# Convolution phases and the gated product turned by DMA instead of by TensorE, with new orders of work

## The chip, the cores and the metric

One Trainium2 chip, all 8 cores, one launch. Every core runs the same program on its own 16 samples (512 of 4096 rows) and reads the same weights. The time is that of the slowest core, in microseconds. Two runs of the kernel before took 159.3 and 157.44, median 158.37. The profile is of one more execution, on its slowest core (core 4).

## The reference

Four layers are added to the running `x` (128 samples, 32 channels, 512 columns). Each has a per-sample part ("cond") and then a row-wise part ("ffn"), and `x = x + ffn(cond(x))`:

```
# layers 0, 2, 3: a small network on the condition mixes 8 kernels into one 32x32 matrix per sample
att = softmax(mlp(embedding));  agg_w = einsum('bk,koi->boi', att, weight)
out = einsum('boi,bih->boh', agg_w, x) + agg_b[:, :, None]
# layer 1: a grouped convolution of 9 taps along the 512 columns
out = conv_general_dilated(x, weight, padding=4, groups=4) + ctx[:, :, None] + bias
# ffn of layers 0, 1, 3: dense 512x512 in fp32, plus routed low-rank experts
base = x @ W_base.T + b;  out = base + (x @ A * route_w) @ B
# ffn of layer 2: quantised gate, up and down products, inner width 1376
q, s = quant_act(rmsnorm(x));  h = silu(q @ Wgq.T * s * wsg) * (q @ Wuq.T * s * wsu)
q2, s2 = quant_act(h)          # scale by the row's largest, round to integers up to 127
out = (q2 @ Wdq.T) * s2 * wsd
```

## The kernel before

A core's 512 rows are four tiles (t = 0 to 3) of 128 rows, kept in `x` ([128 rows, 4, 512]). A tile holds 4 samples (`SPT`) of 32 channels (`CH`). Tiles go through layers 0, 1, 2, 3 in turn, and different tiles are in different layers at the same time. Each engine has its program written out as a list of calls, one instruction group each (`base(0, 1, 2)` is layer 0, tile 1, quarter 2 of the dense product); an engine does its calls strictly in that order, and semaphores hold a call until its inputs are there. SyncE (SP) only issues DMAs; a wait in its list holds every DMA behind it.

Three streams share the first 85 us. The fp32 weights come in 16 pieces and are split in a high and a low part (`split_high` on ScalarE, `split_low` on VectorE or GpSimd). The gate, up and down weights come in 15 groups; each is scanned, scaled, rounded, turned by TensorE (`turn_weights`) and kept as bf16 (`keep_weights`). And layers 0 and 1 run on the tiles. `load_piece` and `load_group` wait until an earlier user of the slot is done. The first `gate` needs all 15 groups; the scales of the weights go through HBM (`scales_to_dram`, `scales_to_rows`).

**The convolution** (layer 1) works on phases: the 512 columns are 128 places j times 4 phases q (`PH`), and a matrix product over (phase, channel) on the partitions does the taps. To get there, the kernel before turns a tile twice on TensorE: `turn_x` (line 1629) makes four fp32 transposes of the strided columns into bank X2, `phases` (line 719, ScalarE) copies the bank to SBUF, `turn_phases` (line 1637) makes four more, and `phases_high` (line 725) and `phases_low` (line 1203) split what is in the bank. `convolve` follows (9 passes), then `convolved` and `turn_convolved` turn it back. The bias of layer 1 is added to `x` by GpSimd (`add_bias`, line 497) after `turn_x` has read it. `residual` (line 1199) on VectorE writes `x` at the end of layers 0, 1 and 3.

**The gated product** (layer 2): per tile there are 4 chunks of gate and up (line 1728), scaled on VectorE (`gate_scaled`, `up_scaled`), `silu` on ScalarE and `gated` on GpSimd; `largest` and `product_scale` (VectorE) find the row's scale. `round_product` (line 763, ScalarE, three pieces) rounds by adding a large constant. `turn_product` (line 1753) makes 11 bf16 transposes of the integers in banks G, U, G; `quantised_product` (lines 774 and 776, ScalarE, four copies) brings them back as bf16 to `q2_t`; `down` (line 1763) is 11 passes in three parts; `down_scaled` and `add_down` end the layer. Layer 3's `cond_turned` (lines 1605, 1612) follows.

## Time and profile before

| | |
|---|---|
| runs shown | 157.44 and 159.3 us, median 158.37 |
| profiled execution | 158.81 us; span of its slowest core 157.1 us |
| spans of the 8 cores | 149.7 to 157.1 us |
| TensorE busy | 147.4 us, 94% of the span, 938 matrix passes |
| VectorE, ScalarE, GpSimd busy | 113.7, 103.3, 72.5 us |
| DMA | 19.39 MB, nearly all before 80 us |

Matrix passes overlap in the records: a pass's bar includes the time in which it drains, so the time it holds the engine is read from its start to the start of the next pass. Idle time of an engine that is not the bound costs nothing. A DMA issue on SyncE is a bar of its own, and its landing comes later.

### The profile page before, as it was taken

How to read it: one execution, taken by the hardware profiler on the slowest of the kernel's cores; microseconds unless marked ns; L12 is line 12 of the kernel's file. 1: busy time of each engine (PE TensorE's matmuls, PEld its weight loads, DVE VectorE, ACT ScalarE, POOL GpSimd, SP SyncE). 2: the span in 40 equal slices, each digit the busy share in tenths (PEclk: the TensorE clock that was granted, in tenths of full speed). 3: DMA queues.
4: the chain of work that ended last, by engine and by line, in shares of the span. 5: the costliest groups of instructions: out<-in, count | busy, mean ns of one | idle time of the engine just before them, and what ended most of it. 6: DMA issues, size and time to landing. Idle time of an engine off the chain costs nothing.

```text
span 157.1 us, 3036 instructions; the slowest of 8 cores (149.7 to 157.1 us)
## 1 busy us (share of the span) xinstructions
PE 147.4 (94%) x938; PEld 111.0 (71%) x938; DVE 113.7 (72%) x382; ACT 103.3 (66%) x230; POOL 72.5 (46%) x85
## 2 busy tenths in 40 slices
PE   4999999998999994999999999999999999899992
PEld 1788797986777772988786677655676474667892
DVE  2055877996799944894676999979998987466462
ACT  2497324879899885549899845992484994951220
POOL 5005046558628463811099694129434548324300
PEclk9999699999999998589999999999999999999999
DMA  5895985879996879870284000000000000010103
GB/s 114 170 296 154 328 282 165 201 208 298 333 297 209 177 144 293 272 248 23 11 260 160 2 0 4 0 2 0 4 0 0 0 0 4 0 69 0 71 0 134
DMA packets 11673, 19.39 MB, mean 123 GB/s; under 512 B 1799, under 2 KB 4169, under 8 KB 11657
## 3 DMA queue, kind: packets, MB, share of 16 engines
q1 hardware_dynamic: 11287, 19.02, 42.5%
q10 hardware_dynamic: 370, 0.17, 0.7%
q8 instruction: 8, 0.13, 0.3%
q14 instruction: 8, 0.07, 0.1%
HBM read 18.13 MB, written 1.06 MB: 122 GB/s over the span
## 4 chain that ended last, share of the span: by engine, by line
PE 68%; DMA 12%; DVE 7%; ACT 4%; issue 3%; SPq 2%; POOL 1%; DVEq 0%; POOLq 0%
DMA x<-in_x 7%; PE X L1612 6%; PE G L1728 6%; DMA gu<-in_w 6%; PE U L1728 5%; PE X L1507 4%; PE YA L311 3%; PE YB L311 3%; PE YA L313 3%; PE YA L312 3%; PE X L1763 3%; PE YB L312 3%; PE YB L313 3%; PE HB L1672 3%; PE X L1621 2%
## 5 line engine op out<-in xcount | busy, mean ns | idle before, releaser
L497 POOL TENSOR_TENSOR x<-x,bias 128x512 f32<-128x512 f32 x12 | 15.3, 1283 | 11.4 <-PE X L1612 7.5
L515 POOL TENSOR_TENSOR late<-gu 128x344 f32<-128x344 f32 x16 | 14.6, 925 | 11.1 <-ACT gu L757 7.7
L1612 PE MATMUL X<-bd,x 128*128 128x128 f32 x64 | 10.9, 323 | 1.5 <-DMA x<-in_x 1.5
L757 ACT ACTIVATE gu<-gu,s 128x344 f32<-128x344 f32 x16 | 9.1, 579 | 5.0 <-DVE gu L1249 4.7
L1612 PEld LDWEIGHTS X<-bd,x 128*128 128x128 f32 x64 | 9.2, 222 | 4.3 <-DMA x<-in_x 2.3
L1728 PE MATMUL G<-wgu,q_t 128*128 128x344 bf16 x64 | 12.0, 310 | 0.2 <-DVE gu L1249 0.2
L1728 PE MATMUL U<-wgu,q_t 128*128 128x344 bf16 x64 | 12.0, 309 | 0.0
L311 PE MATMUL YB<-w_both,c_hi 128*128 128x512 f32 (+1 forms) x24 | 10.9, 455 | 0.0
L311 PE MATMUL YA<-w_both,c_hi 128*128 128x512 f32 x24 | 10.9, 454 | 0.0
L469 POOL TENSOR_SCALAR late<-late,winv 128x512 f32<-128x512 f32 (+1 forms) x7 | 4.8, 680 | 12.4 <-DVE winv L1020 12.4
L1763 PE MATMUL X<-wd,q_t 128*128 128x512 bf16 (+1 forms) x44 | 10.5, 379 | 0.0
L312 PE MATMUL YB<-w_both,c_hi 128*128 128x512 f32 (+1 forms) x24 | 9.5, 395 | 0.0
L313 PE MATMUL YA<-w_both,c_lo 128*128 128x512 f32 x24 | 9.5, 394 | 0.0
L763 ACT ACTIVATE late<-late,s2inv 128x512 f32<-128x512 f32 (+1 forms) x12 | 7.4, 668 | 3.1 <-DVE s2inv L1273 3.1
L312 PE MATMUL YA<-w_both,c_hi 128*128 128x512 f32 x24 | 9.4, 393 | 0.0
L1249 DVE TENSOR_TENSOR gu<-G,wgu_s 128x344 f32<-128x344 f32 x16 | 8.2, 513 | 1.7 <-PE G L1728 1.1
L1672 PE MATMUL HB<-w_both,c_hi 128*128 128x272 f32 (+1 forms) x48 | 8.7, 303 | 0.7 <-DVE hwt_lo L1191 0.7
L313 PE MATMUL YB<-w_both,c_lo 128*128 128x512 f32 (+1 forms) x24 | 9.3, 387 | 0.0
L695 ACT ACTIVATE small<-HB 128x136 f32<-128x136 f32 (+1 forms) x12 | 3.4, 287 | 8.5 <-PE HB L1676 8.5
L1728 PEld LDWEIGHTS G<-wgu,q_t 128*128 128x128 bf16 x64 | 5.5, 98 | 4.9 <-issue 2.2
L1260 DVE TENSOR_REDUCE am<-late 128x1 f32<-128x344 f32 x16 | 8.0, 504 | 1.3 <-POOL late L515 1.3
L1728 PEld LDWEIGHTS U<-wgu,q_t 128*128 128x128 bf16 x64 | 6.0, 98 | 4.0 <-issue 0.9
(273 smaller groups left out, 450.3 us busy)
## 6 DMA issues: line engine op xcount, KB each, us to landing
late<-in_wgu SPq DMA_DIRECT2D x12, 256.0 KB, 5.3
wgu_s<-in_wgu SPq DMA_DIRECT2D x7, 256.0 KB, 6.6
wgu_s<-scales SPq DMA_DIRECT2D x4, 344.0 KB, 5.4
gu<-in_w SPq DMA_DIRECT2D x4, 324.0 KB, 8.2
x<-in_x SPq DMA_DIRECT2D x4, 256.0 KB, 7.9
late<-in_wd SPq DMA_DIRECT2D x4, 256.0 KB, 6.0
bias<-in_bias SPq DMA_DIRECT2D x3, 256.0 KB, 9.5
wgu_s<-in_wd SPq DMA_DIRECT2D x3, 256.0 KB, 6.8
```

The costliest lines, as they stand in the source:

```text
L311: nc.tensor.matmul(out, lh, rh, start=start, stop=False, **kw)
L312: nc.tensor.matmul(out, lh, rl, start=False, stop=False, **kw)
L313: return nc.tensor.matmul(out, ll, rh, start=False, stop=stop, **kw)
L497: g.tensor_tensor(x[:, t, :], x[:, t, :], bias[l][:, :], ALU.add).then_inc(xb_ok[l], 1)
L515: g.tensor_tensor(hh[t % 2][:, c * ICH:(c + 1) * ICH], gu[:, c % 2, 1, :], gu[:, c % 2, 0, :], ALU.mult).then_inc(h_ok, 1)
L757: s.activation(v, v, ACT.Silu, scale=s1[t][:, :]).then_inc(silu_ok, 1)
L1249: v.tensor_tensor(gu[:, c % 2, 0, :], bank["G"][:, 0:ICH], wgu_s[:, c * ICH:(c + 1) * ICH], ALU.mult).then_inc(g_ok, 1)
L1260: v.tensor_reduce(am4[:, t, c:c + 1], hh[t % 2][:, c * ICH:(c + 1) * ICH], axis=AX.X, op=ALU.max, apply_absolute_value=True).then_inc(am_o ...
L1612: last = mm(condbank[l][:, k * P:(k + 1) * P], x[:, t, k * P:(k + 1) * P], bd[l][:, t, :], start=False, stop=(k == KH - 1))
L1672: mm(hb[:, 0:2 * n].rearrange("p (a n) -> p a n", a=2), hi[:, k, :], w_both[l][:, :, k, H:], start=(k == 0), stop=False)
L1728: last = mm(bank[b][:, 0:ICH], q_t[t % 2][:, k, :], wgu[:, k, at:at + ICH], start=(k == 0), stop=(k == KH - 1))
L1763: last = mm(bank["X3"][:, :], q2_t[0:w, c, :], wd[0:w, c, :], start=(c == 0), stop=(c == IK - 1))
```

## The change

**Phases.** `residual` of layer 0 writes its result in phase order to `xq` (the SBUF that was `xt`) and no longer to `x`. `send_phases(t)` on SyncE then issues 16 copies from SBUF to SBUF (one per phase and sample: 32 partitions, 512 bytes each) to `xraw`, which lies in the space of `bias3`. `phases_high` and `phases_low` read `xraw`. GpSimd's `add_bias(1, t)` reads `xq` and writes `x`. `turn_x`, `phases` and `turn_phases` are gone.

**Product.** `round_product` has two pieces, 640 and 736 columns. `product_integers` on GpSimd takes the constant off and writes bf16 rows `q2_rows`; `send_product` on SyncE issues one transposing DMA per piece to `q2_t`; `down` waits for its landing and has two parts (5 and 6 passes). `turn_product` and `quantised_product` are gone.

**Orders.** All five lists are reordered. Their core follows (the full lists are long; what the text speaks of is here).

```diff
+SPLITS = (0, 5, 11)
-        xt = conv_work[:, 0, :].rearrange("p (s r c) -> p s r c", s=SPT, r=PH)
+        xq = conv_work[:, 0, :].rearrange("p (q j) -> p q j", q=PH)
+        xraw = bias[3][:, :].rearrange("p (s j) -> p s j", s=SPT)
+            def send_phases(t):
+                after(sp, x_ok[0], t)
+                after(sp, xp_hi_ok, t - 1)
+                after(sp, xp_lo_ok, t - 1)
+                for q in range(PH):
+                    for s in range(SPT):
+                        sp.dma_start(xraw[q * CH:(q + 1) * CH, s, :],
+                                     xq[s * CH:(s + 1) * CH, q, :]).then_inc(in_phases[t], 16)
+            def send_product(k, t):
+                a, b = SPLITS[k], SPLITS[k + 1]
+                if t == 0:
+                    sp.wait_ge(tail_ok, 1)
+                after(sp, r2b_ok, t, 2, k + 1)
+                after(sp, dn_mm, t - 1)
+                sp.dma_start_transpose(q2_t[:, a:b, :], q2_rows[:, a * P:b * P]).then_inc(in_q2[k], 16)
+            def product_integers(k, t):
+                a, b = SPLITS[k] * P, min(SPLITS[k + 1] * P, INNER)
+                after(pool, r2_ok, t, 2, k + 1)
+                if t:
+                    pool.wait_ge(in_q2[k], 16 * t)
+                else:
+                    pool.wait_ge(w_lo_ok, PIECES)
+                g.tensor_scalar(q2_rows[:, a:b], hh[t % 2][:, a:b], -MAGIC, None, ALU.add).then_inc(r2b_ok, 1)
             def phases_high(t):
-                after(act, t1b_mm, t)
+                act.wait_ge(in_phases[t], 16 * PH * SPT)
...
             def residual(l, t):
                 after(dve, xb_ok[l], t)
+                if l == 0:
+                    if t:
+                        after(dve, xb_ok[1], t - 1)
+                        dve.wait_ge(in_phases[t - 1], 16 * PH * SPT)
+                    after(dve, y_mm[0], t)
+                    v.tensor_tensor(xq.rearrange("p q j -> p j q"), ybank(0, t)[:, :].rearrange("p (j q) -> p j q", q=PH),
+                                    x[:, t, :].rearrange("p (j q) -> p j q", q=PH), ALU.add).then_inc(x_ok[0], 1)
+                    return
...
             def down(k, t, free=None):
-                after(pe, q2t_ok, t, 4, (1, 2, 4)[k])
+                pe.wait_ge(in_q2[k], 16 * (t + 1))
```

SyncE's new list, in its order: networks, group 0, pieces 0 to 2, group 1, pieces 3 and 4, context, x 0, groups 2 and 3, row 0, piece 5, group 4, row 1, x 1, kernels, group 5, piece 6, group 6, pieces 7 and 8, x 2, piece 9, **phases 0**, groups 7 to 9, pieces 10 and 11, group 10, piece 12, **phases 1**, group 11, piece 13, router, group 12, map, x 3, groups 13 and 14, **phases 2**, pieces 14 and 15, row 2, the scales, **phases 3**, product (0, 0), row 3, product (1, 0), then the other six products and the stores. Before, x 0 came right after piece 0, and x 3 after group 12.

TensorE's new list, cut around the removed calls:

```diff
+            turn_weights(6, 0)
+            turn_weights(6, 1)
             convolve(0, free=(xp_lo_ok, 0))       # before: ahead of turn_weights(5, 0) and experts(0, 1)
...
+            turn_weights(9, 0)
+            turn_weights(9, 1)
+            convolve(1, free=(cz_ok, 0))          # before: ahead of turn_weights(9, 0) and base(1, 0, 1)
...
             cond_turned(0, 3, free=(c_lo_ok[1], 1))   # experts(1, 0) now behind it
...
             gate(0, 0, free=None)                 # base(1, 2, 1) and cond_rows(1) now behind it
             up(0, 0, free=None)
...
             gate(0, 1, free=(g_ok, 0, NCH, 4))
+            convolve(3, free=(cz_ok, 2))          # before: behind up(0, 0)
...
             up(3, 3, free=(u_ok, 3, NCH, 3))
             base(3, 1, 0)
             down(0, 2, free=(x3s_ok, 1))
             down(1, 2)
+            base(3, 0, 1)
             hidden_logits(3, 1, free=(hwt_lo_ok[3], 0))
+            base(3, 0, 2)
+            base(3, 0, 3)
+            cond_turned(3, 2, free=(c_lo_ok[3], 1))
+            base(3, 1, 1)
             experts(3, 0)
+            turn_hidden(3, 1, free=(rt[3], 1, RT3, 3))
+            base(3, 1, 2)
+            hidden_logits(3, 2, free=(hwt_lo_ok[3], 1))
             down(0, 3, free=(x3s_ok, 2))
             down(1, 3)
```

On GpSimd `product_integers(0, 0)` and `(1, 0)` stand ahead of `gated(1, 1)`; on ScalarE `phases_high(3)` stands ahead of `silu(3, 0)`; on VectorE `split_low(0)` stands right behind `attention_shares`.

## Rows read from the trace of the kernel before

**Rows 1.** The page, part 1: busy time, share and count per engine.

```profile
PE 147.4 (94%) x938; PEld 111.0 (71%) x938; DVE 113.7 (72%) x382; ACT 103.3 (66%) x230; POOL 72.5 (46%) x85
```

**Rows 2.** Table by stage: stretch, length, busy time (count) per engine, clock, DMA share, GB/s.

```profile
21.00:65.00 44.00, 40.54 (x272) 32.94 (x272) 34.96 (x120) 32.63 (x73) 25.87 (x28) 0.96 0.87 245
65.00:85.00 20.00, 20.00 (x127) 15.98 (x125) 13.78 (x50) 16.99 (x43) 8.54 (x9) 0.92 0.52 154
85.00:119.00 34.00, 34.00 (x215) 23.21 (x214) 30.86 (x91) 23.63 (x49) 19.62 (x23) 1.00 0.01 1
```

**Rows 3.** TensorE in time, 28 to 36 us: start, length, line, tiles, shape, count.

```profile
28.69 0.40 PE L312 MATMUL YB<-w_both,c_hi 128*128 128x512 f32 x1
28.92 0.40 PE L313 MATMUL YB<-w_both,c_lo 128*128 128x512 f32 x1
29.16 0.64 PE L1629 MATMUL X<-ident,x 128*128 128x128 f32 x4
29.63 0.39 PE L1493 MATMUL U<-ident_b,wgu_s 128*128 128x128 bf16 x4
...
32.37 0.60 PE L1637 MATMUL X<-ident,conv_work 128*128 128x128 f32 x4
```

**Rows 4.** The same near 100 us, at the product's transposes.

```profile
100.45 0.39 PE L1753 MATMUL G<-ident_b,late 128*128 128x128 bf16 x4
100.67 0.39 PE L1753 MATMUL U<-ident_b,late 128*128 128x128 bf16 x4
```

**Rows 5.** Table of two lines alone: ScalarE busy time (count) of 719, then 774.

```profile
0.00:157.10 157.10, 2.48 (x4) 0.97 0.44 123
...
0.00:157.10 157.10, 5.96 (x12) 0.97 0.44 123
```

**Rows 6.** SyncE's queue in time: start, length, line, tiles, DMAs issued.

```profile
13.40 0.91 SPq L354 DMA_DIRECT2D late<-in_wgu  x2
...
53.61 1.48 SPq L354 DMA_DIRECT2D late<-in_wd  x2
...
78.71 1.00 SPq L369 DMA_DIRECT2D wd_s<-scales  x1
```

**Rows 7.** DMA issues by tile: count, KB each, median us to landing.

```profile
x<-in_x SPq DMA_DIRECT2D x4, 256.0 KB, 7.9
...
wgu_s<-scales SPq DMA_DIRECT2D x4, 344.0 KB, 5.4
...
out<-x SPq DMA_DIRECT2D x2, 128.0 KB, 1.8
...
q_t<-in_w SPq DMA_DIRECT2D x1, 328.0 KB, 10.9
```

**Rows 8.** VectorE, then TensorE in time: first residual, first two convolutions.

```profile
27.78 0.69 DVE L1199 TENSOR_TENSOR x<-YA,x 128x512 f32<-128x512 f32 x1
...
37.55 0.48 PE L311 MATMUL X<-xp_hi,conv_hi 128*128 128x512 f32 x1
...
50.79 0.44 PE L311 MATMUL X<-xp_hi,conv_hi 128*128 128x512 f32 x1
```

**Rows 9.** The chain of waits near 52 us: start, length, what.

```profile
52.30 10.40 DMA x<-in_x
```

**Rows 10.** TensorE in time: first gate product, then the last tile's products.

```profile
85.12 0.75 PE L1728 MATMUL G<-wgu,q_t 128*128 128x344 bf16 x4
...
125.91 0.50 PE L1605 MATMUL X<-bias_in,ones 40*128 40x512 f32 x1
...
127.91 0.75 PE L1728 MATMUL U<-wgu,q_t 128*128 128x344 bf16 x4
...
136.46 2.54 PE L1763 MATMUL X<-wd,q_t 128*128 128x512 bf16 x11
```

**Rows 11.** ScalarE in time: rounding of the last tile's product.

```profile
133.73 1.82 ACT L763 ACTIVATE late<-late,s2inv 128x512 f32<-128x512 f32 x3 [1.79 <-DVE s2inv L1273]
```

**Rows 12.** GpSimd by line: a one-operand pass over 512 columns (busy, mean ns).

```profile
L469 POOL TENSOR_SCALAR late<-late,winv 128x512 f32<-128x512 f32 x6 | 4.2, 698 | 12.4 <-DVE winv L1020 12.4
```

More of the change, by code:

```diff
@@ L1621, in cond_rows @@
                 mm(bank["X1"][:, :], bd[2][:, t, :], x[:, t, :], start=True, stop=True).then_inc(cond_mm[2], 1)
-            def turn_x(t, free):
-                after(pe, x_ok[0], t)
-                freed(free)
-                rows = x[:, t, :].rearrange("p (j q) -> p q j", q=PH)
-                for q in range(PH):
-                    last = tr(bank["X2"][:, q * P:(q + 1) * P], rows[:, q, :], ident[:, :])
-                last.then_inc(t1_mm, 1)
-            def turn_phases(t, free):
-                after(pe, xt_ok, t)
-                freed(free)
-                for q in range(SPT):
-                    last = tr(bank["X2"][:, q * NJ:(q + 1) * NJ], xt[:, q, :, :].rearrange("p q c -> p (q c)"),
-                              ident[:, :])
-                last.then_inc(t1b_mm, 1)
             def convolve(t, free):
@@ L1934, in _ @@
             cond_rows(3, free=(qt_ok, 2))
+            gate(2, 2, free=(g_ok, 2, NCH, 2))
             up(2, 2, free=(u_ok, 2, NCH, 2))
-            base(3, 0, 0)
-            gate(2, 2, free=(g_ok, 2, NCH, 2))
-            hidden_logits(3, 0, free=(hwt_lo_ok[1], 3))
+            cond_turned(3, 0, free=(cz_ok, 3))
             gate(3, 2, free=(g_ok, 2, NCH, 3))
             up(3, 2, free=(u_ok, 2, NCH, 3))
-            base(3, 0, 1)
-            turn_product(0, 1, free=(g_ok, 2, NCH, 4))
+            down(0, 1, free=(x3s_ok, 0))
@@ L1953, in _ @@
+            hidden_logits(3, 0, free=(hwt_lo_ok[1], 3))
+            gate(1, 3, free=(g_ok, 3, NCH, 1))
+            base(3, 0, 0)
             up(1, 3, free=(u_ok, 3, NCH, 1))
+            cond_turned(3, 1, free=(c_lo_ok[3], 0))
             gate(2, 3, free=(g_ok, 3, NCH, 2))
             up(2, 3, free=(u_ok, 3, NCH, 2))
-            cond_turned(3, 1, free=(c_lo_ok[3], 0))
+            turn_hidden(3, 0, free=(rt[3], 0, RT3, 3))
             gate(3, 3, free=(g_ok, 3, NCH, 3))
             up(3, 3, free=(u_ok, 3, NCH, 3))
-            base(3, 0, 3)
```

693 lines of the change are left out of this document (319 added, 374 removed).

## The prediction

> **What bounds the kernel now.** I read the busy times first: TensorE is busy for 147.4 us, 94% of the span, the others for 46 to 72% [rows 1]. An average can hide stages, so the table by stage comes next: TensorE is busy 40.5 of 44.0 us from 21 to 65 us, 20.0 of 20.0 from 65 to 85, and 34.0 of 34.0 from 85 to 119 [rows 2]. So from 65 us on each pass that leaves TensorE's list should give its time back. The 3.5 idle us before 65 belong to loads: the chain of waits runs there through the load of tile 3's `x`, issued at 52.30 us and landed 10.40 us later [rows 9]. SyncE's queue is the second thing to watch, since the change puts its work there. The third is the distance between a tile's last gate and up products and its `down`.
>
> **What TensorE no longer does.** A pass holds the engine from its start to the next start. The four fp32 transposes of `turn_x` hold it from 29.16 to 29.63, 0.47 us; those of `turn_phases` have a bar 0.04 shorter (0.60 against 0.64), so 0.43 [rows 3]. Over four tiles that is 3.6 us. Four transposes of the product take 0.22 us (100.45 to 100.67), the group of three in proportion 0.16 [rows 4]: 0.60 per tile, 2.4 in all. Sum 6.0 us. That is the most the change can give directly.
>
> **The other engines.** ScalarE loses `phases` (2.48 us) and line 774's copies (5.96) [rows 5]. That is off the bound, so I count nothing for it; it could give up to 1 us in the last tile. GpSimd gets eight passes. A one-operand pass over 512 columns takes 0.70 us [rows 12], so 640 columns cost 0.87 and 736 1.0: 7.5 us on an engine that is 46% busy [rows 1]. `gated(1, 1)` and the scaling of later chunks on VectorE queue behind the first two; what hides them is that GpSimd has nothing else due there, and without that cover each would add 0.9 to 1.0 us to the gate chain. The strided reads of `residual` and `add_bias` I cost like the straight ones (0.69 us a pass [rows 8]), at nothing more. If they were twice as slow, 0.7 us per tile would sit on the way to the copies. The zeroing of 32 columns at the start is hidden by the wait for the first loads.
>
> **Convolution 0.** The copies now stand in SyncE's queue. Two issues take 0.91 us, 0.47 for one with its gap; with many transfers outstanding two took 1.48, 0.76 for one [rows 6]. No copy inside SBUF is in this trace. I take 0.47, as each copy is small and no load is issued between them, so the rings empty; 0.76 stays as the bad end. 16 issues: 7.5 us (12 at worst). Landing: the nearest row is a 128 KB store, 1.8 us on idle rings, the other end is 7.9 us of a load among loads [rows 7]; I take 2.4, nearer to the idle case. The residual of tile 0 ends at 28.5 [rows 8]. So: 28.5 + 7.5 + 2.4 = 38.4, plus the high part on ScalarE (0.62, as 2.48 for four [rows 5]) and the low part on VectorE (0.69): 39.7. TensorE came to this convolution at 37.55 [rows 8]. In the new order it has 0.9 less before it, and `experts(0, 1)` (three passes 0.23 apart [rows 3], 0.7) and four `turn_weights` (0.9) more: 38.2. It waits 1.5 us, and all of its list waits behind.
>
> **Convolution 1.** Behind the first 16 copies SyncE has 11 load issues (5.2 us), from 36.0 to 41.2, past the 39.7 at which tile 0's buffers are free. Then 7.5 + 2.4 + 1.3: ready at 52.4. TensorE: 50.79 [rows 8], less 1.8, plus a base part (0.7) and two `turn_weights` (0.4), plus the 1.5 of wait: 51.6. It waits 0.8.
>
> **Loads.** 32 copies stand ahead of tile 3's `x`. From 48.7 there are nine more issues, so it is issued at 52.9, 0.6 later than before, though the list ahead was 15 us longer: before, the queue stood waiting for slots. With the median landing of 7.9 us [rows 7] it lands at 60.8, with the old 10.4 [rows 9] at 63.3, against 62.7 before. TensorE would be there at about 60. `experts(1, 0)` (0.7) is now behind this point, which has to be taken off. So the first stage gives 62.7 - 60.8 - 0.7 = 1.2 us, with ends of -1.3 and 2.0, and not the 2.7 us of removed transposes. The later load of tile 0's `x` costs half a microsecond at most and is inside this, as the stage is set by the last load.
>
> **Convolutions 2 and 3.** Tile 2's copies are issued from about 57 to 64.5 and ready at 68; TensorE reaches them behind three groups of weights at about 70: nothing. Tile 3's stand behind the scales, whose last issue ends at 79.7 [rows 6]. Shifted by the 1.2 gained they are ready at 78.5 + 7.5 + 2.4 + 1.3 = 89.7. TensorE gets to `gate(0, 0)` at 85.12 [rows 10] less 1.2, 0.9 and about 1.5 moved behind it, and then has some 8.5 us ahead of this convolution: 90. They meet. I take a wait of 0.5 (0 to 3). On ScalarE `silu(3, 0)` stands behind `phases_high(3)`: a late landing stops the gate chain too. The transposes gone give 0.9 here.
>
> **The product.** For tile 3: from `up(3, 3)` at 127.91 [rows 10] to its rounding at 133.73 [rows 11] is 5.8 us. The rounding takes 0.85 for 640 columns (1.82 for three pieces), GpSimd 0.87. So a transposing DMA is issued 7.5 us behind `up(3, 3)`. Between `up(3, 3)` and `down` (136.46) lie 8.55 us; less two tiles' transposes (1.2), plus four base parts (2.8) and a `cond_turned` (2.0 with a gate product, 125.91 to 127.91, so 1.4 alone) [rows 10] makes 11.5. An added logits product I leave out against waits inside the old stretch. That leaves 4.0 us for issue and landing; the other tiles have 0.3 to 1.2 more by the same count. The second piece comes 1.0 us later and five `down` passes cover as much. No transposing DMA is in the trace. From below: 0.47 + 1.8; from above 0.76 + 10.9, the slowest load [rows 7]. I take 3.0, near the stores, as both sides are in SBUF and the rings are empty after 85 us (DMA share 0.01 [rows 2]). So no wait, and 2.4 us are gained.
>
> The Trainium skill speaks both ways. "DMA: Bandwidth & Descriptors", section "Latency and other measured facts", gives transposing DMAs 261 GB/s or more; 160 KB would move in an estimated 0.6 us. "VectorE: DVE Perf Modes", section "The three transpose paths", gives 1.309 us for one 128x128 block by DMA. Five blocks would be an estimated 6.5 us and six 7.9; it is weighed as a rival below. No row here shows either.
>
> **Sum.** 1.2 (first stage) + 0.9 - 0.5 (tile 3's phases) + 2.4 (product) = 4.0. The profiled execution took 158.8 us for a span of 157.1; it becomes 154.8. The median of the runs shown is 0.4 lower: **154.4 us**.
>
> **Rivals.**
> *The copies arrive late.* If they land after 5.4 us, as the broadcast of the scales did on a nearly empty queue [rows 7], convolution 0 waits 3.0 longer. The second 16 start 1.5 later, so convolution 1 is 4.5 late in all; the loads behind move along. The 4.0 are gone: 158.5. Slower issues do the same (0.29 us more on each is 4.6 per 16). For it: 64 issues on a queue on which loads depend. Against: they run on rings that drain meanwhile.
>
> *The transposing DMA is slower than its cover, and the kernel is slower than before.* Each of the four `down` waits by what exceeds 4.0 us; the cover does not grow, since what TensorE has ahead of `down` is fixed by its list. At 6.4 us it is 4 x 2.4 = 9.6: 164. At 11.7 it would be 185. It costs 2% against before from 5.8 us on. For it: its buffers are single, so the two pieces and the next tile follow each other on one queue. Against: in the trace small transfers on idle rings land in 2 us. By the figure that the Trainium skill's "VectorE: DVE Perf Modes" gives for a block, the first pieces alone would add an estimated 4 x 2.5 (+ issue) and give 165 to 167, and far more if the second piece queues behind the first.
>
> *Nothing waits.* Issues of 0.35 us and quick landings: all 6.0 us come back, and the wait for tile 3's `x` shrinks too: 151.5. Against: the first stage is set by loads in either kernel.
>
> **Chances.** Forecast 0.48 (its own range 152 to 156.5, with 0.06 of it above 155.2), late copies 0.23, slow transposing DMA 0.24, nothing waits 0.05. A measurement of this kernel can tell 2% from no change, so the lines are at 155.2 and 161.5: faster 0.47, within 2% 0.29, slower 0.24. The range of 8 in 10 goes from 150.5, the end at which all ends are good, to 165, which takes in the slow DMA at moderate size and leaves out its long tail.
>
> **What would show it.** Right: 862 TensorE passes instead of 938; TensorE still over 90% busy; 16 issues in 7 to 8 us; waits below 2 us ahead of convolutions 0 and 1; `down` never waiting for a DMA; the saving mostly behind 65 us. Wrong: SyncE's issues near 0.8 us; a wait for the copies above 3 us, or for `x` of tile 3 beyond 63 us; a transposing DMA over 4 us from issue to landing with TensorE idle ahead of `down`, or GpSimd standing at `product_integers` with `gated` behind it. A lower granted clock in a stretch where TensorE stands waiting would make any of these dearer.

## The result, and the profile after

The changed kernel takes 180.7 us (median of 11 runs), the kernel before 158.0 beside it (10 runs): ratio 1.148, 95% interval 1.142 to 1.154. It is 23 us slower, where 4 us less was forecast. The profiled execution took 180.2 us, its spans 172.5 to 178.5 us. Ratios leave disturbed executions out; where a run below has no ratio, too few were left.

The page of the changed kernel, its busy times and its chain (shares of the span by engine, then by line):

```profile
PE 149.5 (84%) x858; PEld 109.5 (61%) x862; DVE 120.7 (68%) x383; ACT 96.1 (54%) x206; POOL 89.0 (50%) x93
...
PE 35%; SPq 19%; DMA 15%; DVE 11%; issue 10%; POOL 6%; ACT 3%; DVEq 0%; POOLq 0%
SPq L341 15%; DMA wgu_s<-in_wgu 4%; POOL wslot L569 4%; DMA late<-in_wgu 4%; PE X L1638 3%; PE X L1760 3%; DMA q_t<-wslot 3%; DMA bias<-conv_work 3%; PE X L1533 3%; SPq L371 2%; PE YA L316 2%; PE YA L318 2%; PE YA L317 2%; PE YB L318 1%; POOL late L558 1%
```

The passes went as the diff says (858 recorded against 938 in [rows 1]), but TensorE's bars grew by 2 us in sum instead of shrinking by 6, and its share fell from 94 to 84%. SyncE's queue is the second longest part of the chain, and line 341, which issues the copies, is 15 of its 19%. The stages, for the slowest core (busy us and count per engine, then granted clock, DMA share, GB/s):

```profile
26.00:50.00 24.00, 19.82 (x121) 15.22 (x119) 16.47 (x47) 15.34 (x31) 14.67 (x13) 0.93 0.79 207
50.00:65.00 15.00, 12.87 (x75) 10.24 (x75) 10.45 (x37) 8.22 (x21) 4.86 (x5) 0.89 0.71 188
65.00:87.00 22.00, 15.35 (x105) 11.83 (x105) 18.41 (x57) 16.54 (x40) 12.61 (x12) 1.00 0.67 186
```

TensorE stands for 4.2, 2.1 and 6.7 us in these three, where the kernel before had 3.5 us in all from 21 to 65 and none from 65 to 85 [rows 2]. The loss is not in one place, so I followed it with milestones. This table, which all the experiments use, gives the time at which a TensorE step starts, the median of the eight cores of the profiled execution of each kernel (the kernels below the second row are explained with their experiments):

| kernel | first hidden logits | cond_turned(0, 2) | convolve 0 | 1 | 2 | gate(0, 0) | convolve 3 | down(0, 3) | last experts |
|---|---|---|---|---|---|---|---|---|---|
| before | 19.6 | 36.2 | 37.9 | 50.8 | 67.2 | 81.1 | 82.2 | 132.4 | 149.4 |
| after | 25.5 | 42.1 | 48.1 | 64.0 | 86.5 | 98.0 | 110.3 | 160.1 | 173.3 |
| a_both_pe | 25.6 | 43.5 | 47.4 | 60.7 | 82.0 | 93.8 | 103.8 | 154.2 | 166.7 |
| a_phases_pe | 25.9 | 44.2 | 48.1 | 61.4 | 82.8 | 93.9 | 103.9 | 151.4 | 164.3 |
| a_four_copies | 24.5 | 40.0 | 44.7 | 57.4 | 78.4 | 89.9 | 99.7 | 147.2 | 160.1 |
| a_dram | 25.6 | 41.1 | 48.1 | 63.6 | 84.7 | 95.8 | 106.0 | 153.5 | 166.4 |
| f_new_start | 26.0 | 44.3 | 47.7 | 61.1 | 76.1 | 90.2 | 91.3 | 141.5 | 158.5 |
| f_new_head | 25.7 | 44.2 | 48.1 | 61.4 | 82.7 | 95.4 | 96.5 | 146.7 | 163.7 |
| c_head3 | 20.5 | 35.6 | 37.6 | 51.2 | 67.4 | 81.8 | 82.9 | 138.7 | 151.6 |

The changed kernel has lost 6 us before any copy is issued, 17 by the first gate multiplication, 28 at the last product, of which 4 come back, since more work stands ahead of it. Each row is one execution: six kernels here have the order of the kernel before up to the first gate multiplication, and their first hidden logits start at 18.4 to 20.5 us and that multiplication at 79.4 to 81.8. A difference of 2 us or less between two rows tells nothing by itself.

**The start.** TensorE in time in the changed kernel (start, length, line, tiles, count, idle time before and what ended it), then VectorE:

```profile
8.59 0.82 PE L1533 MATMUL X<-ident_b 128*128 128x128 bf16 x6
...
12.39 0.25 PE L1572 MATMUL HB<-ident,conv_work 16*40 16x16 f32 x3 [2.83 <-DVE conv_work L1060]
12.57 2.74 PE L1533 MATMUL X<-ident_b 128*128 128x128 bf16 x24
```

```profile
8.79 1.28 DVE L1024 TENSOR_REDUCE wam<-late 128x1 f32<-128x512 f32 x2 [6.45 <-DMA late<-in_wgu]
...
10.39 0.17 DVE L1050 TENSOR_TENSOR att<-HB,b2row 16x24 f32<-16x24 f32 x1
```

The weight maxima, which wait for a load, now stand ahead of the reading of the attention logits, and the 24 filler multiplications (nobody reads their result) that covered this wait stand behind `turn_attention`. In the kernel before the same fillers ran from 8.81 us and the turning followed at 11.48 with no wait. Neither move stands in the excerpt of the lists above.

**The clock.** TensorE runs at one of two levels, a granted clock of 1.00 (2.4 GHz) or 0.50 (1.2 GHz). The same steps of the changed kernel on core 2, then on core 0:

```profile
17.78 1.12 PE L1627 MATMUL X<-first_bias,ones 8*128 8x512 f32 x2
...
21.91 0.79 PE L1680 MATMUL HB<-w_both,c_hi 128*128 128x272 f32 x4
```

```profile
19.41 2.07 PE L1627 MATMUL X<-first_bias,ones 8*128 8x512 f32 x2
...
26.36 0.83 PE L1680 MATMUL HB<-w_both,c_hi 128*128 128x272 f32 x3
```

Core 2 reaches the full level at 15.9 us, core 0 at 26.7, and its passes take twice as long until then. The granted clock says 1.00 for core 0 up to there, because its records begin with the first change; the lengths of the passes tell the level. So it is in all cores: three have the full level by 15.9 us and start the first hidden logits at 21.9 to 23.1, five have it from 24.5 to 26.7 on and start them at 25.4 to 26.7. TensorE had stood for 2.8 to 5.4 us between 8 and 15.5 us on every core. In the kernel before it stood for 0.3 to 1.9 us there and all cores reach the full level by 13.5 us (five of them lose it again for 3.4 us from 15.4 to 16.9 us on, core 6 from 8.4 to 22.0). Some 3 of the 6 us at the start therefore come through the clock. That it follows the stands is read from the order of events; no run changes it alone.

It goes on behind the start. Core 0 in two of its four later stretches at the lower level:

```profile
50.60:54.00 3.40, 3.40 (x9) 2.62 (x9) 2.27 (x5) 0.00 (x0) 0.95 (x1) 0.50 0.96 264
88.10:91.50 3.40, 3.40 (x9) 2.21 (x8) 0.29 (x1) 0.80 (x2) 0.00 (x0) 0.50 0.05 14
```

They follow the stands ahead of convolutions 0 and 2 (2.7 us to 50.4, 4.2 to 87.1). From 28 us to the end the median core spends 15.4 us at the lower level in the changed kernel and 2.2 in the kernel before. A pass takes twice as long there, so half of what TensorE is busy in these stretches is lost: an estimated 7.2 us against 1.1. This is where the bars come from that should have shrunk.

**The copies.** SyncE's queue in time (start, length, what, how many), the first and the third set:

```profile
34.22 10.36 SPq L341 DMA_DIRECT2D bias<-conv_work  x16
...
71.78 10.56 SPq L341 DMA_DIRECT2D bias<-conv_work  x16
82.44 0.53 SPq L365 DMA_DIRECT2D q_t<-in_w  x1
```

Sixteen issues take 10.4 us, 0.65 each, and the weights behind the third set, which were issued at 61.6 us before, go out at 82.44. What follows the first set, all engines in time:

```profile
46.72 0.63 ACT L777 ACTIVATE xp_hi<-bias 128x512 fp32r<-128x512 f32 x1 [1.83 <-DMA bias<-conv_work]
...
47.41 1.06 DVE L1220 TENSOR_TENSOR conv_work<-YB,x 128x512 f32<-128x512 f32 x1 [3.66 <-PE YB L318]
...
48.31 1.85 DVE L1229 TENSOR_TENSOR xp_lo<-bias,xp_hi 128x512 fp32r<-128x512 f32 x1
...
50.42 0.61 PE L316 MATMUL X<-xp_hi,conv_hi 128*128 128x512 f32 x1 [2.67 <-DVE xp_lo L1229]
```

The copies have landed at 46.7. VectorE does the next tile's residual first, since its order says so; that one waited for `experts(0, 1)` on TensorE, and `phases_low(0)` starts 1.0 us after the high parts are ready. Forecast for the end of `phases_low(0)` was 39.7, measured 50.2 on this core and 47.9 in the median of the eight: core 0 alone has a pass of 1.85 us there, the others 0.66 to 0.68.

### The profile page after: what moved, and what is told of

Its sections match the earlier page's. It is cut to its first block, busy times and chain, and to the rows that moved or that the text cites. A ratio compares the mean times of both kernels' runs of the same rounds, so it can differ in the third digit from the quotient of the medians.

```text
span 178.5 us, 2924 instructions; the slowest of 8 cores (172.5 to 178.5 us)
## 1 busy us (share of the span) xinstructions
PE 149.5 (84%) x858; PEld 109.5 (61%) x862; DVE 120.7 (68%) x383; ACT 96.1 (54%) x206; POOL 89.0 (50%) x93
## 4 chain that ended last, share of the span: by engine, by line
PE 35%; SPq 19%; DMA 15%; DVE 11%; issue 10%; POOL 6%; ACT 3%; DVEq 0%; POOLq 0%
SPq L341 15%; DMA wgu_s<-in_wgu 4%; POOL wslot L569 4%; DMA late<-in_wgu 4%; PE X L1638 3%; PE X L1760 3%; DMA q_t<-wslot 3%; DMA bias<-conv_work 3%; PE X L1533 3%; SPq L371 2%; PE YA L316 2%; PE YA L318 2%; PE YA L317 2%; PE YB L318 1%; POOL late L558 1%
## 5 line engine op out<-in xcount | busy, mean ns | idle before, releaser
L316 PE MATMUL X<-xp_hi,conv_hi 128*128 128x512 f32 x12 | 6.4, 532 | 12.4 <-ACT xp_hi L777 5.5
L569 POOL TENSOR_SCALAR wslot<-late 128x640 bf16<-128x640 f32 (+1 forms) x8 | 15.4, 1934 | 1.0 <-ACT late L814 1.0
L1024 DVE TENSOR_REDUCE wam<-late 128x1 f32<-128x512 f32 x12 | 7.6, 676 | 7.8 <-DMA late<-in_wgu 7.8
L574 POOL TENSOR_TENSOR x<-x,late 128x512 f32<-128x512 f32 x4 | 5.1, 1284 | 12.2 <-DVE late L1307 12.2
L316 PE MATMUL YB<-w_both,c_hi 128*128 128x512 f32 (+1 forms) x24 | 10.9, 453 | 0.0
L540 POOL TENSOR_TENSOR x<-x,bias 128x512 f32<-128x512 f32 x8 | 10.1, 1277 | 0.3 <-PE X L1638 0.3
L786 ACT ACTIVATE conv_work<-X,conv_bias 128x128 f32<-128x128 f32 x16 | 4.6, 369 | 10.1 <-PE X L318 10.1
L1280 DVE TENSOR_TENSOR gu<-U,wgu_s 128x344 f32<-128x344 f32 x16 | 8.2, 511 | 2.6 <-PE U L1736 2.4
L814 ACT ACTIVATE late<-late,s2inv 128x640 f32<-128x640 f32 (+1 forms) x8 | 6.5, 862 | 5.0 <-DVE s2inv L1299 5.0
L1680 PEld LDWEIGHTS HB<-w_both,c_hi 128*128 128x128 f32 x48 | 7.4, 194 | 2.8 <-ACT c_hi L747 0.9
```

The costliest lines, as they stand in the source:

```text
L316: nc.tensor.matmul(out, lh, rh, start=start, stop=False, **kw)
L540: g.tensor_tensor(x[:, t, :], x[:, t, :], bias[l][:, :], ALU.add).then_inc(xb_ok[l], 1)
L569: g.tensor_scalar(q2_rows[:, a:b], hh[t % 2][:, a:b], -MAGIC, None, ALU.add).then_inc(r2b_ok, 1)
L1680: mm(hb[:, 0:2 * n].rearrange("p (a n) -> p a n", a=2), hi[:, k, :], w_both[l][:, :, k, H:], start=(k == 0), stop=False)
```

## The experiments

Where microseconds are worked out from ratios, 1% is 1.565 us (the kernel before took 156.5 us beside the second set of runs). A wait "ahead of" a step is the time from the start of the call before it, less the 15% quantile of what calls of that kind took in three of the kernels, median of the cores.

**1. Each part undone or done alone.** a_phases_pe, against the changed kernel:

```diff
-  send_phases(t)                   # SyncE: 16 copies a tile
+  turn_x(t); turn_phases(t)        # TensorE;  + phases(t) on ScalarE
```

> The changed kernel with the phases given back to TensorE (turn_x, phases and turn_phases as in the kernel before, no small SBUF copies, contiguous residual and bias passes); the product stays with DMA and every other instruction keeps the order of the changed kernel. Theory (the copies are the largest loss: 10.4 us of issues and 3.6 us of landing ahead of each of four convolutions, and the loads that stand behind them on the queue): TensorE gets 3.6 us of work back and loses the waits ahead of the convolutions, 160 to 168 us, 165 taken, ratio 1.045. Rival B (the new fixed orders cost the time, whoever does the turning): 178 us or more, ratio 1.13 or more. Rival C (the product by DMA and its GpSimd passes cost the time): 177 us or more too; the next run tells B from C.

Measured 172.5 us, ratio 1.106 (1.099 to 1.113). All three expectations missed: the copies cost 6.6 us net of the 3.6 us of transposes that they save, less than the 15 I had put on them, and the first convolution still starts at 48.1 us without any copy. 16 us are left that no copy explains. Part of the 6.6 comes through the clock: from 28 us on the median core of this kernel is at the lower level for 3.6 us, an estimated 1.6 us lost, against 15.4 and 7.2 with the copies.

a_product_pe, against the changed kernel:

```diff
-  product_integers(k, t); send_product(k, t)
+  turn_product(k, t); quantised_product(k, t)
```

> The changed kernel with the product given back to TensorE (turn_product and the ScalarE casts as before, no GpSimd passes product_integers, no transposing DMA); the phases stay with the small SBUF copies and every other instruction keeps the order of the changed kernel. Theory (this part costs about what it gives): TensorE gets 2.4 us back and some 2 to 4 us of waits around the expert layer go, 177 to 181 us, 179 taken, ratio 1.135. Rival C (transposing DMA and GpSimd passes of 1.9 us are the main cost): 168 us or less, ratio 1.07 or less. Rival B (orders): 181 us or more.

182.6 us, ratio 1.171 (1.159 to 1.182). That is the number of Rival B. The product by DMA is 3.6 us better than TensorE's transposes in this order; Rival C falls, and so do my 2 to 4 us of waits.

b_product_dma, against the kernel before:

```diff
-  turn_product(k, t); quantised_product(k, t)
+  product_integers(k, t); send_product(k, t)   # down(k, t) moved 5 to 8 us later
```

> The kernel before with one part of the change alone: the product goes through two GpSimd passes and two transposing DMAs per tile, TensorE's turn_product and the ScalarE casts are gone. The order of the kernel before stays except for what has to wait for the product: the down multiplications of a tile, what adds them to x and the first step of the last layer that reads it stand some 5 to 8 us later. Theory: 2.4 us of TensorE work go, 1 to 3 us of waits come, 157 to 160 us, ratio 0.99 to 1.01. Rival C: 163 us or more, ratio 1.03 or more.

182.3 us, ratio 1.165 (1.154 to 1.176). The number is that of Rival C, but it isn't the price of the DMA, as c_head in experiment 6 shows. To `gate(0, 0)` it keeps step with the kernel before (79.8 us); then my own order loses. TensorE in time:

```profile
135.22 0.49 PE L1616 MATMUL X<-bias_in,ones 40*128 40x512 f32 x1
139.86 1.46 PE L1623 MATMUL X<-bd,x 128*128 128x128 f32 x7 [4.14 <-POOL x L553]
```

`add_down(1)` stands on GpSimd behind products of the next tile. It shows how much a handful of misplaced calls costs in this kernel, and nothing on the change.

**2. The start undone.** a_start:

```diff
   all engines and the load queue, up to the first tile's weighing:
-  order of the changed kernel
+  order of the kernel before
```

> The changed kernel with one thing undone: up to the first tile's expert weighting each engine and the load queue run in the order of the kernel before (the 24 filler multiplications stand ahead of the turning of the attention again, and the vector engine reads the attention logits before the first weight maxima). The phases and the product stay with DMA. Theory (three separate losses, one of them at the start, where the first hidden logits came at 26.36 us instead of 20.55): 5 to 6 us go, 174.5 us, ratio to the kernel before 1.105. Rival A (the start does not matter, because the copies of the first tile's rows and the loads behind them are what the first stages wait for): under 2 us go, 178.5 to 180 us, ratio 1.13 to 1.15.

182.4 us (median of 4, 156.1 beside it), more than either expectation. The first hidden logits do come at 20.5 us, and then TensorE stands 4.3 us ahead of `turn_weights(1, 0)`: the new TensorE order wants the second group's weights earlier than the old vector and load order has them. The mixture was at fault, so this run can't tell. The next one moves less:

```diff
 vector:   + attention_logits_out()   ahead of largest_weights(0)
           weight_scales(0)           behind attention_shares
           + keep_attention()         ahead of bias_of_first and split_low(0)
 tensor:   + fill(24)                 ahead of turn_attention
           + fill(17)                 ahead of repeat_attention
```

> The changed kernel with only the attention's start undone: the vector engine reads the attention logits before the first weight maxima, and the 24 and 17 filler multiplications stand ahead of the turning and the repeating of the attention; the loads, ScalarE, GpSimd and the later weight maxima keep the order of the changed kernel. In the run that took the whole start from the kernel before, the 5.0 us won by the first hidden logits (20.5 instead of 25.5 us) were lost again at the next weights to turn (a wait of 4.3 us), because their maxima then came later. Theory G (that wait was made by the mixed orders): it doesn't come, 4 to 5 us go, 175 us, ratio 1.115. Rival A (the copies and loads of the first two tiles hold the next stages anyway): the first hidden logits come by 3 us or more earlier and the first convolution still at 48 us, 178 us or more, ratio 1.14.

178.7 us, ratio 1.134 (1.122 to 1.146): about 2 us, though the interval overlaps that of the changed kernel. The first hidden logits come at 23.3 us, not at 20.5, the first convolution at 45.6, not 48, and the last experts at 171.2, not 173.3: the 2 us go through to the end. Neither theory had the size. The clock is part of what is left: in this run too all eight cores are at the lower level from 17.9 us at the latest, and none has the full level again before 21.9. How the rest divides between loads and order wasn't taken apart.

**3. The orders alone.** a_both_pe undoes both DMA parts and keeps the order:

```diff
-  send_phases, product_integers, send_product
+  turn_x, phases, turn_phases, turn_product, quantised_product
   every other call where the changed kernel has it
```

> The new orders alone: phases and product both on TensorE, as in the kernel before, and every engine and the load queue in the order of the changed kernel. Theory D (the new orders, not the DMAs, cost most of the time: with the phases back on TensorE the changed kernel was still 1.106 times the kernel before): 172 to 177 us, 174 taken, ratio 1.115, since the product's 2.4 us of TensorE work come back. Rival C (what was left over 156 us in that run was the product by DMA and its GpSimd passes): 158 to 163 us, ratio below 1.05.

173.8 us, ratio 1.108 (1.097 to 1.120). This is the kernel before in its operations, and it is 17 us slower: the new orders alone. Theory D holds. Together with run set 1 this gives a square: by ratio, phases by DMA cost 6.6 us (1.148 - 1.106) beside the product by DMA and 9.8 us (1.171 - 1.108) beside the product on TensorE; the product by DMA gives 0.3 us beside the phases on TensorE and 3.6 us beside the copies. The 0.3 is far inside the intervals, so there it can't be told from nothing; the 3.6 is just clear of them.

One instruction of that order, moved (a_both_conv2, against a_both_pe):

```diff
 vector:
+  phases_low(2)
   router01_pick(0, 3)
   keep_scales()
   router01_weigh(1, 1)
-  phases_low(2)
```

> The new orders alone (as a_both_pe) with one vector instruction moved: the low parts of the third tile's phases are taken ahead of the router's picking of tile 3, not behind it, the reading of the turned scales and the weighing of tile 1. The phases' high parts were there at 79.3 us in a_both_pe, the low parts at 82.1 us, and TensorE stood for 2.8 us ahead of the third convolution. Theory K (the new vector order itself makes this wait): the convolution starts 2 us earlier and 1 to 2 us of it reach the end, ratio 1.095 to 1.10. Rival L (the scales and the weighing, now later, hold the first rows' bias and the turning behind the convolution instead): under 0.5 us, ratio 1.108.

171.5 us, ratio 1.096 (1.086 to 1.106): 2 us at the end. The intervals of the two kernels overlap; the traces carry theory K. In the median of the cores the wait ahead of the third convolution fell from 2.8 to 0.7 us, and the last experts start at 164.1 us in place of 166.7. The rows of a_both_pe, all engines:

```profile
78.65 0.60 ACT L727 ACTIVATE xp_hi<-X 128x512 fp32r<-128x512 f32 x1
...
79.39 0.27 PE L1514 MATMUL X<-ident,wscale 128*26 128x128 f32 x1
...
79.70 0.28 DVE L1027 COPY wscale_t<-X 26x128 f32<-26x128 f32 x1
...
80.70 0.17 DVE L1149 SCALAR_TENSOR_TENSOR weights<-kept,ex 128x8 f32<-128x8 f32 x1 [0.72 <-ACT ex L708]
...
81.38 0.68 DVE L1205 TENSOR_TENSOR xp_lo<-X,xp_hi 128x512 fp32r<-128x512 f32 x1
...
82.20 0.76 PE L313 MATMUL X<-xp_hi,conv_hi 128*128 128x512 f32 x1 [2.54 <-DVE xp_lo L1205]
```

The high parts are ready at 79.25, but the low parts stand behind a router step that waits for ScalarE, and TensorE has `turn_scales` and then at once the convolution. With the call moved, VectorE and then TensorE:

```profile
80.33 0.69 DVE L1205 TENSOR_TENSOR xp_lo<-X,xp_hi 128x512 fp32r<-128x512 f32 x1 [0.50 <-ACT xp_hi L727]
...
81.82 0.27 DVE L1027 COPY wscale_t<-X 26x128 f32<-26x128 f32 x1
```

```profile
81.17 0.47 PE L313 MATMUL X<-xp_hi,conv_hi 128*128 128x512 f32 x1 [0.45 <-DVE xp_lo L1205]
```

On core 0 the stand fell from 2.5 to 0.5 us, and it could be read in the diff: which call each engine has ahead of the one that TensorE needs.

**4. Where the orders lose.** The two orders were cut and joined. f_new_start and f_new_head are the kernel before in its operations, e_start_both is a_both_pe:

```diff
 f_new_start:   order of the changed kernel | order of before,  cut at cond_turned(0, 2)
 f_new_head:    order of the changed kernel | order of before,  cut at gate(0, 0)
 e_start_both:  order of before | order of the changed kernel,  cut at cond_turned(0, 2)
```

> The new orders alone (phases and product on TensorE, as a_both_pe), but with every engine and the load queue in the order of the kernel before until the conditioning of the third tile; from there on the changed kernel's order. Theory M (the start's loss goes through to the end: in a_both_pe the first hidden logits came 6.0 us and the third tile's conditioning 7.3 us later than in the kernel before, medians of the cores): 7 us less than a_both_pe's 173.8 us, 167 us, ratio 1.065. Rival N (the stages behind it have their own bound, the loads and the four convolutions, and take the start up): the third tile's conditioning comes at 36 to 37 us and the first gate multiplication still after 92 us, ratio 1.10 or more.

175.6 us, ratio 1.108 (1.099 to 1.117). The number is that of Rival N, but its condition didn't hold (the third tile's conditioning came at 43.1 us, not at 36 to 37). Like a_start it told nothing: `turn_weights(5, ...)` waited 5.3 us for weights that the old order has later. The other way round the seam is clean:

> The kernel before, its operations unchanged (phases and product on TensorE), with the changed kernel's order on every engine and the load queue up to the conditioning of the third tile, and its own order from there on. The other way round (e_start_both) TensorE stood for 5.3 us at the weights of group 5, because the new TensorE order wants weights earlier than the old loads and vector passes supply them, so it told nothing; here the seam leaves nothing short. Theory M (the start's loss goes through): the third tile's conditioning comes 7 us later than in the kernel before, 0.5 us of TensorE work is moved ahead of it, 6 to 7 us reach the end, 163 us, ratio 1.04. Rival N (the stages behind take it up): the conditioning comes 7 us later and the first gate multiplication less than 3 us later, ratio 1.015 or less.

166.2 us, ratio 1.057 (1.038 to 1.075): 9 us, all through to the end (8.1 at the cut, 9.1 at the last experts). Theory M. The clock shows here as well: two cores have the full level by 19.2 us and take 157.4 and 157.7 us, six from 25.0 to 27.8 on and take 161.2 to 165.5.

> The kernel before, its operations unchanged, with the changed kernel's order on every engine and the load queue up to the first gate multiplication, and its own order from there on. Theory M: the first gate multiplication comes at 95 to 96 us as in a_both_pe with 1.6 us of TensorE work more ahead of it, 14 to 15 us later than in the kernel before, and all of it reaches the end, 170 us, ratio 1.09 to 1.10. Rival N (part of it is lost only together with the new order of the second half, which puts the last convolution behind the second tile's first gate multiplication): ratio 1.07 or less.

172.9 us, ratio 1.096 (1.078 to 1.114): 15 us, also all through. So of the orders' 17 us some 9 are lost before `cond_turned(0, 2)`, 6 more up to the first gate multiplication and about 2 behind it (the intervals are 2 to 4% wide, so the last 2 us can't be told from nothing). The kernel is a chain of stages without slack; nothing takes a late start up.

**5. The copies taken apart.** a_four_copies:

```diff
   for q in range(PH):
-      for s in range(SPT):
-          dma(xraw[q*CH:(q+1)*CH, s, :], xq[s*CH:(s+1)*CH, q, :])
+      dma(xraw[q*CH:(q+1)*CH, :, :], xq[q*CH:(q+1)*CH, :, :])
```

> The changed kernel with 4 copies of 64 KB per tile in place of 16 of 16 KB, each from 32 partitions to the same 32 partitions, so the same bytes move but the phases aren't put in their places (that part of the computation is changed). Theory E (the 16 issues in a row hold the convolutions: 12 x 0.63 = 7.6 us fewer per tile, against waits of 3.3, 2.9, 3.9 and 3.7 us ahead of the four convolutions): 8 to 11 us go, 168 to 171 us, ratio 1.09. Rival F (what follows the issues, 3.6 us of landing and the passes of ScalarE and VectorE behind their fixed orders, holds them): 2 us or less go, 177 us or more, ratio 1.135.

170.0 us, ratio 1.083 (1.073 to 1.094): 10 us, theory E. The copies go from 32 partitions to the same 32, so this kernel leaves out putting the phases in their places; it prices the issues alone. The same bytes in 4 issues, SyncE in time:

```profile
34.15 2.57 SPq L340 DMA_DIRECT2D bias<-conv_work  x4
36.76 0.58 SPq L369 DMA_DIRECT2D wgu_s<-in_wgu  x1
```

The issue cost is by the DMA (2.57 / 4 = 0.64, 16 KB or 64 KB alike), so what counts is their number. The four also land later (5.6 us in the median against 3.6) and win all the same. With four the copies would be 3.6 us better than the transposes (1.083 against 1.106). The waits ahead of the four convolutions fell from 3.3, 2.9, 3.9 and 3.7 us to 2.3, 0.9, 2.8 and 1.1; a_both_pe, with no copies, has 1.4, 0.9, 2.8 and 0.8. What is left there is the order's.

a_dram sends the phases with 5 issues, and puts them in their places:

```diff
-  16 copies
+  dma(phases_dram, conv_work[:, 0, :]); wait for it
+  for q in range(PH): dma(xraw[q*CH:(q+1)*CH, :, :], phases_dram by q)
```

> The changed kernel with the phases sent another way: one DMA of the tile to memory, a wait for it, and four DMAs of 64 KB back into the phases' places, 5 issues in place of 16. Theory E (issues in a row): some 0.6 + 3 (landing) + 2.5 + 3 (landing) = 9 us from the sum to the phases in place of 10.4 + 3.6 = 14; the run with four copies took 7.6 us off that way and won 10 us, so 5 to 7 us go here: 173 us, ratio 1.105. Rival J (a way through memory lands in over 5 us each time and its wait blocks the load queue as long as the 16 issues did): 1 us or less goes, ratio 1.14 or more.

179.0 us (median of 4, 157.1 beside it). That is near the rival, but by the rule of the ratios only one execution counts, the profiled one, and it took 174.4, near theory E's 173. In its trace nothing is gained up to convolution 0 (48.1 us, as in the changed kernel), 2.2 us by the first gate multiplication and 6.9 by the last experts, inside theory E's 5 to 7. One execution leaves it open; it leans to theory E. SyncE in time, and the DMA issues (count, KB each, median us to landing):

```profile
34.40 0.69 SPq L340 DMA_DIRECT2D phases<-conv_work  x1
42.15 2.53 SPq L346 DMA_DIRECT2D bias<-phases  x4
```

```profile
phases<-conv_work SPq DMA_DIRECT2D x4, 256.0 KB, 6.1
...
bias<-phases SPq DMA_DIRECT2D x16, 64.0 KB, 2.3
```

The store took up to 7.7 us to land the first time, among the loads issued before it, and the wait holds the load queue as long as the issues did (10.3 us). For the third and fourth set it is 5.8 and 6.4 us, against 10.6 and 10.8: the rival's mechanism holds for the first two tiles alone.

**6. The product by DMA in an order that fits.** Order of before up to a cut, that of the changed kernel from there; phases on TensorE, product by DMA:

```diff
 c_head:   cut at gate(0, 0)
 c_head2:  c_head, and vector: expert_members() behind router3_pick(0)
 c_act:    c_head2, and product_integers on ScalarE in place of GpSimd
 c_head3:  c_act, but cut at gate(0, 1)
```

> The orders cut in two: up to the first gate multiplication every engine and the load queue run as in the kernel before, phases on TensorE; from there on they run in the order of the changed kernel, with the product by GpSimd passes and transposing DMA. Theory D (the order up to the first gate multiplication is the loss: that multiplication came at 93.9 us with the phases back on TensorE, the median of the cores, and at 81.1 us in the kernel before; from there to the end it was 70.4 against 68.3 us with 1.6 us of TensorE work moved behind it): 156 to 160 us, 158 taken, ratio 1.01. Rival C (the product by DMA costs some 10 us wherever it stands, as in the kernel before with the product by DMA, 1.165): 165 us or more, ratio 1.06 or more.

162.8 us, ratio 1.020 (1.009 to 1.031): by ratio nearer to theory D than to Rival C, and the 26 us of b_product_dma were not the DMA's.

> The orders cut in two as in c_head, with the seam mended: the member table of the last layer's experts (2.8 us on the vector engine, which stood ahead of the first gate's scaling at the seam and made TensorE wait 3.4 us) goes back to where the kernel before has it. Theory D: those 3.4 us go and the rest stays, 154.5 to 158 us, 156 taken, ratio 1.00. Rival C (GpSimd's passes of 1.8 and 2.05 us, nine tenths of its time from 107 to 136 us, set the end, so the 3.4 us come back as waits there): 158.5 us or more, ratio 1.015 or more.

160.6 us, ratio 1.019 (1.010 to 1.028): no gain, the number of Rival C. Whether its reason, GpSimd's long passes, is the right one is the next run's question. The wait of 3.4 us became 1.0, and 1.9 us appeared ahead of `gate(2, 0)`.

> The same kernel as c_head2 with one thing changed: the two passes per tile that turn the rounded product into bf16 run on ScalarE, right behind the rounding, and not on GpSimd, which loses 15.5 us of work. Theory H (GpSimd's double-length passes are the price of the product by DMA: they hold the gated products behind them and hand the DMA its data 3.9 us after the rounding): ScalarE does a pass in 0.8 to 0.9 us as its rounding of the same columns, the DMA starts some 2 us earlier, and the waits of 1.3 us ahead of gate(3, 2) and of about a us around the down multiplications go: 2 to 3 us less than c_head2, 153.5 us, ratio 0.98. Rival I (TensorE's list of work there is full enough to hide them): within 1 us of c_head2.

160.2 us, ratio 1.023 (1.017 to 1.029): as c_head2, rival I. The two groups that answer to each other are shown below. GpSimd's busy time fell by 15 us (87.6 to 72.5) and nothing moved, so its passes are not what c_head2 pays for.

> As c_act (product by ScalarE passes and transposing DMA, phases on TensorE), with the cut between the orders later: every engine runs in the order of the kernel before up to the second tile's first gate multiplication instead of the first tile's. c_act had 8.5 us of waits up to its first gate multiplication as the kernel before has, and then 1.0 us ahead of up(1, 0) and 1.9 us ahead of gate(2, 0) that the kernel before has not. Theory O (these are waits of the new order around the second layer, not of the DMA): they go, 2.5 to 3 us less than c_act, 157 us, ratio 1.00. Rival P (the second layer's chain, not the place of the cut, sets them, or what is won comes back as a wait on the product of the first tile): within 1 us of c_act, ratio 1.015 to 1.025.

160.4 us (158.6 beside it), ratio 1.009 (1.004 to 1.015): between theory O (1.00) and rival P, and closest to the kernel before. A wait of 1.9 us came back ahead of `up(1, 1)`, and 1.4 ahead of `up(3, 1)`, both in the new order behind the cut. From its cut it takes 60.8 us (90.8 to 151.6), the kernel before 59.3 (90.1 to 149.4). By this count, of one execution each (c_head3's took 161.6 us, more than its median), the product by DMA has its 2.4 us eaten by waits of the order that makes room for it. Whether an order exists in which they stay is open: no kernel here beat the kernel before.

## Why the prediction was wrong, step by step

The step that failed first is the one under **Convolution 0** and **Loads** that took every start time from the old trace and corrected it by the TensorE work added or taken away ahead of it ("in the new order it has 0.9 less before it", "costs half a microsecond at most and is inside this"). That treats a new order on five engines as free. It cost 17 us alone (a_both_pe), 9 of them before the first use of what the copies bring. It works in two ways: a call finds its input later, and the clock was at its lower level behind TensorE's stands. The rivals had the same gap: none was "the order itself".

- **TensorE's 6.0 us removed**: the passes are gone (858 recorded), but its bars sum to 149.5 us. The prediction named a lower clock where TensorE stands as something that would make a wait dearer and gave it no term. By the estimates above it lost 7.2 us behind 28 us, 6 more than in the kernel before, and some 3 more at the start. The clock is no cause beside the orders and copies, since by the order of events it follows the waits they make, and the experiments' numbers contain it. It isn't all either: in a_phases_pe two cores are at the full level from 27 us on to the end and take 167.0 us.
- **Issues at 0.47 us**: 0.65, the term sized too low by 2.9 us for 16. The wrong mark "near 0.8" wasn't reached. **Landing 2.4**: 3.6. **Strided passes at nothing**: the residual 1.07 for 0.69, `add_bias(1, ...)` 1.65 for 1.28: half of the bad end.
- **Convolution 0 waits 1.5, 1 waits 0.8, 2 nothing, 3 0.5**: 3.3, 2.9, 3.9 and 3.7. For convolution 2 the reason given, that TensorE would come later than the phases, overlooked the place of `phases_low(2)` on VectorE (a_both_conv2).
- **Tile 3's `x` issued at 52.9**: 66.90. Late start and copies add up.
- **Rival "the copies arrive late"**: the mechanism is real and was priced at 4 us; the runs give 6.6 to 9.8 for the whole part, net of the transposes that it saves.
- **The product**: right in kind. GpSimd's passes at 0.87 and 1.0 us were off by a factor of two (below), the transposing DMA at 3.0 was about right (2.7 in the median), and the part gives 0.3 to 3.6 us where 2.4 was forecast. One mark of being wrong did show: tile 0's second DMA, issued right behind the 256 KB load of row 3, took 6.1 us to land (3.7 to 6.7 over the cores), and TensorE stood 1.4 us ahead of `down` (up to 2.5, on five cores). The rival in which this DMA is slower than its cover fell, as the other seven took 2.6 or 2.7 on this core.

DMA issues of the changed kernel (median us from issue to landing), the product's:

```profile
q_t<-wslot SPq DMA_TRANSPOSE x8, 2.7
```

The Trainium skill's "VectorE: DVE Perf Modes", section "The three transpose paths", gives 1.309 us for one block of 128x128 by DMA; taken five times that would be an estimated 6.5 us. The trace has 2.7 us in the median for five or six blocks, so the figure doesn't add up over blocks of one DMA, and the measurement decides.

The forecast rested on a view of the kernel as bound by TensorE's work. It is that, at 94%, only because its order leaves so few waits. The chance for "slower" was 0.24, nearly all of it on the slow transposing DMA, which had next to no part in it.

## What to carry to other kernels

In a kernel whose engines follow hand-laid orders, a diff that reorders them is a change of its own, and here it was the largest one: for each step on the bound engine read what stands ahead of its input on every other engine and in the load queue, at the start above all. Price a DMA part by its number of issues on the queue and by what stands behind them, before its bytes. And test orders by cutting and joining them, with the seam where the first half supplies more than the second needs; in three runs here the seam itself made the wait. Where TensorE stands longer than before, look at the level of its clock too, by the lengths of equal passes where the clock has no record yet.

## What the runs showed of the hardware

A copy inside SBUF holds SyncE's queue for 0.64 us whether it moves 16 or 64 KB, against 0.46 for a load, 0.74 in a crowd (two in 0.91 and in 1.48 us [rows 6]). The fourth set, issued from 97.82 us on when the loads of weights were done, took 10.76 us for 16, so a crowd is not needed for it. A transposing DMA holds the queue for 1.2 us (1.20 to 1.31, once 3.42).

TensorE's filler passes (bf16, 128 columns) start 56 ns apart at the full level of the clock and 107 at the lower one, and the two passes that put in the first bias (line 1601 before, 1627 after) hold it for 1.05 or 2.00 us. The granted clock of a stretch counts as 1.00 ahead of a core's first record.

GpSimd needs twice as long as I scaled for fp32 to bf16: 1.82 us for 640 columns, where fp32 to fp32 takes 0.70 for 512 [rows 12]. By line and form in the changed kernel (busy, mean ns):

```profile
L569 POOL TENSOR_SCALAR wslot<-late 128x736 bf16<-128x736 f32 x4 | 8.2, 2051 | 0.0
L569 POOL TENSOR_SCALAR wslot<-late 128x640 bf16<-128x640 f32 x4 | 7.3, 1817 | 1.0 <-ACT late L814 1.0
L536 POOL TENSOR_TENSOR x<-conv_work,bias 128x512 f32<-128x512 f32 x4 | 6.6, 1654 | 0.2 <-DVE conv_work L1220 0.2
```

and the same passes on ScalarE in c_act:

```profile
L794 ACT ACTIVATE wslot<-late 128x736 bf16<-128x736 f32 x4 | 3.2, 804 | 0.0
L794 ACT ACTIVATE wslot<-late 128x640 bf16<-128x640 f32 x4 | 2.9, 724 | 0.0
```

A VectorE pass with both operands in SBUF took 1.85 us at 48.31 on core 0, while GpSimd ran beside it, and 0.69 in the three later tiles. GpSimd beside it is not enough to explain it: on the seven other cores the same pass took 0.66 to 0.68 with GpSimd running for 0.4 us of it.
